# Cross-attention and FFN block on one core: pairwise bank maxima, rotation of later batches on POOL, maxima of two steps turned together

**Trace summary.** The page is one execution under the profiler, slowest core; times in us unless marked ns, Lnnn a source line. Parts: engine busy times, 40 slices in busy tenths (PEclk is TensorE's granted clock), DMA queues, the critical chain, the costliest instruction groups (busy, mean ns, idle before and its releaser), DMA issues.

```text
span 195.3 us, 6203 instructions
## 1 busy us (share of the span) xinstructions
PE 184.3 (94%) x2455; PEld 154.4 (79%) x2455; DVE 153.0 (78%) x347; ACT 107.9 (55%) x228; POOL 87.3 (45%) x167
## 2 busy tenths in 40 slices
...
GB/s 156 222 63 228 117 168 84 165 164 31 60 83 194 87 86 7 32 112 30 125 204 5 5 3 3 8 3 4 2 5 5 3 0 0 3 0 0 0 2 215
DMA packets 14245, 13.11 MB, mean 67 GB/s; under 512 B 2344, under 2 KB 13448, under 8 KB 14216
## 3 DMA queue, kind: packets, MB, share of 16 engines
...
...
## 4 chain that ended last, share of the span: by engine, by line
PE 82%; DMA 6%; DVE 6%; issue 2%; ACT 1%; SPq 1%; POOLq 0%; ACTq 0%; POOL 0%; DVEq 0%
PE ps L868 27%; PE ps L1029 15%; PE ps L988 14%; PE ps L902 13%; PE ps L893 7%; PE ps L862 5%; DMA qstack<-mT 3%; PE ps L931 2%; DVE mneg L769 2%; DMA x_sb<-in_x 2%; DMA qstack<-rotated_q 1%; ACT probs L649 1%; SPq L369 1%; DVE stats L687 1%; DVE by_cos_k L753 0%
## 5 line engine op out<-in xcount | busy, mean ns | idle before, releaser
L769 DVE TENSOR_REDUCE mneg<-ps 128x2 f32<-128x512 f32 x128 | 80.8, 677 | 7.5 <-PE ps L893 6.8
L649 ACT ACTIVATE probs<-ps 128x512 f32<-128x512 f32 x128 | 69.9, 593 | 24.7 <-PE ps L902 24.4
L902 PEld LDWEIGHTS ps<-qstack,kstack 32*128 32x128 f32 x576 | 34.3, 185 | 12.1 <-issue 10.6
L902 PE MATMUL ps<-qstack,kstack 32*128 32x128 f32 x576 | 42.4, 283 | 0.7 <-DMA qstack<-mT 0.6
L893 PE MATMUL ps<-kstack,qstack 32*128 32x256 f32 x288 | 35.6, 345 | 0.2 <-DMA qstack<-rotated_q 0.2
L988 PE MATMUL ps<-probs,vaug 128*32 128x128 f32 x1024 | 32.7, 275 | 0.7 <-ACT probs L649 0.4
L868 PE MATMUL ps<-x2nT,up 128*128 128x256 f32 x128 | 29.8, 383 | 0.6 <-DVE mneg L769 0.5
L1029 PE MATMUL ps<-down,trig 128*128 128x256 f32 x128 | 29.7, 383 | 0.0
L988 PEld LDWEIGHTS ps<-probs,vaug 128*32 128x32 f32 x1024 | 26.5, 110 | 3.1 <-issue 0.7
L553 POOL TENSOR_SCALAR mnat<-mneg 128x8 fp32r<-128x8 f32 x28 | 5.6, 202 | 51.8 <-DVE mneg L769 51.5
L868 PEld LDWEIGHTS ps<-x2nT,up 128*128 128x128 f32 x128 | 23.8, 190 | 4.1 <-DVE mneg L769 0.9
...
## 6 DMA issues: line engine op xcount, KB each, us to landing
...
```

What stands on the lines that cost most here:

```text
L649: act.activation(probs[M % NPROBS][:, i, :, :, :], bg(("ST", M, i))[:].rearrange("p (s t n) -> p s t n", s=2, t=T), ACT.Exp, scale=SCALE). ...
L769: emptied(dve.tensor_reduce(mneg[M % NNEG][:, i, :], bg(("S", M, i))[:].rearrange("p (s k) -> p s k", s=2), AX.X, ALU.max, negate=True), ( ...
L902: return pe.matmul(bg(("ST", M, i))[:, at:at + P], keys[:, tile(k)], queries, start=(s == 0 and k == 0), stop=(s == 1 and k == 1))
```

**Old kernel.**

| | before |
|---|---|
| timed executions, median of 3 | 197.28 us (196.78 to 197.56) |
| profiled execution | 197.1 us, span 195.3 us |
| busy: PE, DVE, ACT, POOL | 184.3, 153.0, 107.9, 87.3 us |
| TensorE clock, mean of the span | 0.995 of full speed |
| chain that ended last, by engine | PE 82%, DMA 6%, DVE 6%, issue 2%, ACT 1% |

**Reference program.**

```python
xn = layernorm(x)
q = rope(xn @ Wq, pos); k = rope(ctx @ Wk, pos); v = ctx @ Wv      # 32 heads of 8
w = softmax(q @ k.T / sqrt(8), axis=-1)                            # (4, 32, 256, 256)
x = x + (w @ v) @ Wout + bout
h = layernorm(x)
route = sum(top_k(h @ gate_w, 2))
y = square(relu(h @ up_w)) @ down_w + (h @ expert_w) * route
x = x + layernorm(y) * gamma + beta
```

**Modification.** Seven edits, made together. (1) One maximum covers the banks of two strips. (2) From step 4 on two steps share one mh, MT, aMT and sM, and the order of head groups in a query tile becomes 0, 2, 1, 3. (3) For batches 2 and 3 ScalarE copies the projected q and k out of PSUM (ev), and POOL makes the rotary products that VectorE made. (4) The last tile of y is made in two column halves in two banks, its statistics half by half, and VectorE adds epsilon for it. (5) S units give their banks back through a counter of the maxima. (6) All five order lists are new; fillers fall from 29 to 16, S units run up to 8 steps ahead of ST units instead of 6, and several small operations change engine (layer norm 1 of batch 3 to VectorE, reordering of Wq to ScalarE, squares from ten on VectorE and six on POOL to seven and nine). (7) The eight banks are one PSUM tensor.

```diff
 # PE_ORDER, a stretch of each
-B.12.18@7135 PV.4@2 B.14.20@6157 MT.7@4 W.0@0 MT.8@3 B.13.19@4217 PV.5@6 B.15.21@5023 B.16.22@7416
-id.3@2 MT.9@2 PV.6@5 B.17.23@0762 PV.7@4 B.18.24@3150 B.19.25@6724 MT.10@3 id.3@5 x2T.0@5 PV.8@1 B.20.26@0632
+id.3@2 MT.6@0 B.10.18@4523 B.9.17@1067 W.0@4 id.3@2 B.11.19@5023 B.12.20@1467 PV.4@0 B.13.21@4123 B.14.22@5067
+PV.5@4 MT.8@3 id.3@1 B.15.23@2501 B.16.24@3467 PV.6@2 B.17.25@4301 PV.7@5 B.19.27@2467 B.18.26@3501 V.2@4 x2T.0@7
...
-            return M // (T * NM), M // NM % T, M % NM
+            return M // (T * NM), M // NM % T, (0, 2, 1, 3)[M % NM]
...
+                        sp.dma_start(qstack[b][MROW::Q // 2, m::NM // 2, tile(t)].bitcast(f32),
+                                     mT[M // 2 % 2][:].bitcast(f32)).then_inc(m2_sent[M // 2 % 2], 16)
...
+                elif what in ("dK", "dQ"):
...
+                    pool.tensor_tensor(c, d, of(0), ALU.mult)
+                    pool.tensor_tensor(d, d, of(1), ALU.mult).then_inc(products_ready[job(e)], 1)
...
-                    of = mneg[M % NNEG][:]
-                    high, low = (mnat[M % 2][:, :, part, :] for part in range(2))
+                    of = mneg2[M // 2 % NNEG][:]
+                    high, low = (mnat[M // 2 % 2][:, :, part, :] for part in range(2))
...
+                elif what == "ev":
...
+                    copy(src, by_sin[e[1]][:, :, n], x_n(bg(src), n.stop - n.start))
...
-                    emptied(dve.tensor_reduce(mneg[M % NNEG][:, i, :],
-                                              bg(("S", M, i))[:].rearrange("p (s k) -> p s k", s=2),
-                                              AX.X, ALU.max, negate=True), ("S", M, i))
+                    first, second = BANK["S", M, strips.start], BANK["S", M, strips.stop - 1]
+                    two = banks[:, first:second + 1:second - first, :].rearrange("p b (s k) -> p b s k", s=2)
+                    dve.tensor_reduce(to, two, AX.X, ALU.max, negate=True).then_inc(rows_read, 1)
...
-                once(m_sent[M % 2], 16 * (M // 2 + 1))
+                if M < PLAIN:
+                    once(m_sent[M % 2], 16 * (M // 2 + 1))
+                else:
+                    once(m2_sent[M // 2 % 2], 16 * ((M - PLAIN) // 4 + 1))
...
-                        transposes(e, [(mnat[M % 2][:].rearrange("p i a s -> p (i a s)"), 4 * HG)])
+                        transposes(e, [(mnat[M // 2 % 2][:].rearrange("p i a s -> p (i a s)"), 8 * HG)])
...
+                    for to, c in parts_of_y(u):
+                        if what == "dna":
+                            begin(to)
+                        for f in range(2 * groups[0], 2 * groups[-1] + 2):
+                            ins = pe.matmul(bg(to)[:, c], inner[:, f, tile(u % T)], down[:, f, c],
+                                            start=(f == 0), stop=(f == FT - 1))
```

More of the change, by code:

```diff
@@ L7 @@
 PE_ORDER = """
[L8 to L12, removed]
@@ L18 @@
[L18 to L22, removed]
@@ L23 @@
[L23 to L26, removed]
+id.3@0 id.3@0 id.3@0 cT.0@0 id.3@1 id.3@1 id.3@1 id.3@1 TR.0@7 K.0@6 V.0@7 xT.0.0@0 xT.0.1@1 cT.1@2 TR.2@3 Q.0.0@0
@@ new lines @@
+cT.2@4 Q.0.1@5 V.1@6 TR.1@7 xT.1.0@0 K.1@1 id.3@2 TR.3@2 SS.0@4567 SS.1@0123 Q.1.0@7 MT.0@6 xT.2.0@4 SS.2@0156
+MT.1@4 Q.2.0@2 id.3@3 B.1.7@3401 B.2.8@5267 MT.2@4 id.3@0 K.2@0 MT.3@1 B.3.9@4623 xT.3.0@7 B.4.10@0145 PV.0@2
+B.5.11@3167 B.6.12@0245 PV.1@1 B.7.15@2367 B.8.16@0145 Q.3.0@3 MT.4@7 SS.6@0145 PV.2@7 PV.3@6 id.3@2 id.3@2 id.3@2
+id.3@2 MT.6@0 B.10.18@4523 B.9.17@1067 W.0@4 id.3@2 B.11.19@5023 B.12.20@1467 PV.4@0 B.13.21@4123 B.14.22@5067
+PV.5@4 MT.8@3 id.3@1 B.15.23@2501 B.16.24@3467 PV.6@2 B.17.25@4301 PV.7@5 B.19.27@2467 B.18.26@3501 V.2@4 x2T.0@7
@@ new lines @@
+MT.10@3 PV.8@6 B.20.28@5301 W.1@4 E.0@7 MT.12@5 B.21.29@2401 B.22.30@3567 PV.9@4 B.23.31@2501 B.24.32@3467 PV.10@2
+x2T.1@0 B.25.33@1345 B.26.34@2067 PV.11@3 B.27.35@0245 PV.12@1 B.28.36@3267 MT.14@1 up0.0@4 E.1@3 up1.0@1 cT.3@0
+B.29.37@6745 PV.13@1 B.30.38@6023 MT.16@4 up3.0@5 B.31.39@4201 PV.14@3 B.32.40@5267 B.33.41@4301 K.3@5 W.2@6 MT.18@7
+B.34.42@0123 PV.15@6 B.35.43@1745 B.36.44@0623 V.3@7 up2.0@1 dna.0@2 MT.20@3 B.37.45@0145 PV.17@6 PV.16@1
+B.38.46@0645 dnb.0 B.39.47@3045 B.40.48@1267 W.3@3 B.41.49@6701 PV.18@2 PV.19@3 B.42.50@4567 dna.1@0 x2T.2@1
@@ new lines @@
+B.44.52@3245 MT.22@1 dnb.1 x2T.3@7 B.43.51@6245 W.4@1 E.2@6 MT.24@5 B.45.53@4023 PV.21@5 PV.20@0 B.46.54@1423
+B.47.55@5067 E.3@4 B.48.56@1023 up1.1@5 up0.1@0 MT.26@2 B.49.57@3467 PV.22@5 PV.23@1 B.51.59@2467 B.50.58@3501
+up2.1@2 B.52.60@5367 up3.1@0 W.5@1 B.53.61@4523 PV.25@6 PV.24@7 B.55.63@1523 MT.28@0 dna.2@6 x2T.4@7 B.54.62@4201
+dnb.2 B.56.64@3401 TT.28@7256 PV.26@3 TT.29@4017 MT.30@3 dna.3@2 dnb.3 x2T.5@3 TT.30@4510 PV.27@2 PV.28@1 TT.31@6752
+up0.2@3 W.6@1 E.5@2 PV.30@0 PV.29@3 PV.31@0 up3.2@1 up1.2@0 up2.2@7 W.7@0 E.4@3 dna.5@4 dna.4@5 dnb.5 x2T.7@6
@@ L27 @@
+x2T.6@7 dnb.4 up3.3@1 up1.3@0 up0.3@6 up2.3@7 E.7@6 dna.6@0 E.6@7 dnb.6 dna.7@12 dnb.7
 """
 DVE_ORDER = """
[L29 to L42, removed]
@@ L43 @@
-bn2.6 yg.2 sq1.2 sq2.2 sq3.2 dW.7 bn2.7 dE.5 bn3.3 nm2.7 fin.2 dy.4 sq1.3 bn3.4 yg.3 yg.4 sq3.3 dE.6 fin.3 fin.4
-dy.5 bn3.5 yg.5 dE.7 dy.6 bn3.6 yg.6 fin.5 fin.6 dy.7 bn3.7 yg.7 fin.7
+ang bn1.0.1 bn1.0.0 bn1.1.0 nm1.0.1 nm1.0.0 dK.k.0 pad.k.0 nm1.1.0 dQ.q.0.0 pad.q.0.0 dQ.q.0.1 bn1.2.0 bn1.3.0
+dK.k.1 rd.0.1 rd.0.0 rd.1.0 rd.1.1 dQ.q.1.0 rd.2.0 rd.2.1 rd.3.1 rd.3.0 nm1.3.0 rd.4.1 rd.4.0 pT.0 rd.5.1 rd.5.0
+pT.1 rd.7.1 rd.7.0 rd.6.1 rd.6.0 pT.2 pT.3 do.0 rd.8.0 rd.8.1 dW.0 rd.9.1 rd.9.0 pT.4 rd.10.1 rd.10.0 pT.5 bn2.0
@@ new lines @@
+rd.11.1 rd.11.0 pT.6 rd.12.1 pT.7 rd.13.1 rd.12.0 do.1 rd.13.0 dW.1 bn2.1 dE.0 pT.8 rd.14.1 rd.14.0 pT.9 rd.15.1
+rd.15.0 pT.10 rd.16.1 rd.16.0 pT.11 rd.17.1 pT.12 rd.17.0 do.2 dE.1 rd.18.1 sq1.0 pT.13 rd.18.0 rd.19.1 pT.14
+rd.19.0 rd.20.1 dW.2 rd.20.0 pT.15 rd.21.0 rd.21.1 bn2.2 do.3 lo.k.3 rd.22.1 pT.17 nm2.2 rd.22.0 pT.16 dy.0 rd.23.0
+dW.3 rd.23.1 rd.24.1 bn2.3 pT.19 nm2.3 pT.18 rd.24.0 rd.25.0 do.4 rd.25.1 dy.1 dW.4 rd.26.1 pT.21 dE.2 bn3.1 pT.20
+rd.26.0 rd.27.0 rd.27.1 dE.3 yg.1 bn3.0 rd.28.1 pT.22 pT.23 rd.29.1 rd.28.0 bn2.4 do.5 rd.29.0 yg.0 dW.5 rd.30.1
@@ L45 @@
+sq2.1 pT.25 rd.31.1 pT.24 fin.0 rd.30.0 dy.2 fin.1 rd.31.0 pT.26 bn3.2 bn2.5 yg.2 nm2.5 dy.3 pT.27 do.6 pT.28 pT.30
+pT.29 dW.6 dE.5 pT.31 bn2.6 sq0.2 bn3.3 do.7 dW.7 sq3.2 nm2.6 dE.4 bn2.7 sq2.2 nm2.7 sq1.3 sq0.3 yg.3 fin.2 fin.3
+dy.5 bn3.5 yg.5 dy.4 bn3.4 dE.6 dE.7 yg.4 fin.4 dy.6 bn3.6 yg.6 fin.5 fin.6 dy.7 bn3.7 yg.7 fin.7
 """
 ACT_ORDER = """
-ldx.0.0 ldpos probe ldwq ldc.1 ldx.2.0 sin.0 acT.0 aTR.0 axT.0.0 sin.1 axT.0.1 stackk.0 sc.q.0.0.7 acT.1 ldexpert.0
-hi.k.0 aV.0 aTR.2 hi.q.0.1 sc.q.0.1.0 sc.k.0.3 axT.1.0 aTR.1 exptab sc.q.0.1.5 sc.q.0.1.4 aMT.0 sc.k.0.5 aMT.1 aV.1
@@ L49 @@
[L49 to L63, removed]
+ldpos ldx.1.0 ldx.0.0 probe stackk.0 acT.0 ldc.1 sin.0 sin.1 aTR.0 ldx.2.0 wpermq axT.0.0 acT.1 axT.0.1 aV.0 hi.k.0
@@ new lines @@
+aTR.2 sc.q.0.0.7 aV.1 aTR.1 hi.q.0.1 acT.2 axT.1.0 aTR.3 sc.q.0.1.5 exptab lddown.1 sc.q.0.1.0 aMT.0 axT.2.0 aMT.1
+ev.q.2.0 hi.q.1.0 ex.0.1 ex.0.0 ex.0.3 aMT.2 ex.0.2 ev.k.2 aMT.3 ex.1.0 ex.1.1 axT.3.0 ex.1.3 ex.1.2 hi.k.1 ex.2.1
+ex.2.3 ex.2.0 ex.2.2 sc.q.1.0.3 ex.3.1 sc.k.1.3 ex.3.2 ex.3.3 sc.k.1.2 aMT.4 ex.3.0 ev.q.3.0 hi.q.2.0 ldup.1 aMT.6
+ex.4.2 ex.4.3 ex.4.1 ex.4.0 ex.5.1 ex.5.3 ex.5.2 ex.5.0 ex.6.0 ex.6.1 ex.6.3 ex.6.2 aMT.8 hi.k.2 ex.7.0 ex.7.3
+ex.7.2 ex.7.1 ex.8.0 ex.8.1 sc.q.2.0.1 ex.9.1 ex.8.3 ex.8.2 aMT.10 aV.2 ex.9.0 ax2.0 ex.9.2 sc.k.2.3 ex.9.3 hi.q.3.0
@@ new lines @@
+aMT.12 aE.0 ex.10.1 ex.10.0 ex.10.3 ex.10.2 ex.11.0 ex.11.1 ex.11.2 ex.11.3 ax2.1 ex.12.1 ex.12.3 ex.12.2 ex.12.0
+ex.13.1 ex.13.2 aMT.14 aup0.0 ex.13.3 ex.13.0 aE.1 aup1.0 ex.14.0 acT.3 ex.14.3 sc.q.3.0.5 aMT.16 ex.14.2 ex.14.1
+aup3.0 ex.15.1 ex.15.0 ex.15.2 ex.16.1 sc.q.3.0.1 ex.15.3 ex.16.0 ev.k.3 ex.16.3 aMT.18 ex.16.2 ex.17.1 ex.17.0
+hi.k.3 sc.q.3.0.2 ex.17.2 aup2.0 sc.k.3.2 ex.17.3 ex.18.1 ex.18.0 sc.q.3.0.3 aMT.20 sc.k.3.4 ex.18.2 ex.18.3
+sc.k.3.5 aV.3 ex.19.0 ex.19.2 ex.19.1 ex.19.3 ex.20.1 ex.20.0 ex.20.2 ex.20.3 ax2.2 ex.21.3 aMT.22 ex.21.0 ex.21.1
@@ new lines @@
+ex.21.2 aMT.24 ex.22.1 ex.22.0 ax2.3 aE.2 ex.22.3 ex.22.2 ex.23.1 ex.23.0 ex.23.3 aE.3 aup1.1 aMT.26 ex.23.2 ex.24.1
+ex.24.0 aup0.1 ex.25.0 ex.24.3 ex.24.2 aup2.1 ex.25.1 ex.25.2 ex.25.3 ex.26.1 ex.26.0 aup3.1 aMT.28 ex.27.0 ex.26.2
+ax2.4 ex.26.3 ex.27.1 ex.27.2 ex.27.3 ex.28.0 ex.28.1 aMT.30 ex.29.0 ex.28.2 ex.29.2 ex.29.1 ex.28.3 ex.29.3 ex.30.2
+ex.30.1 ax2.5 ex.31.3 ex.31.2 ex.30.0 aup0.2 ex.30.3 ex.31.0 ex.31.1 aup1.2 aup2.2 aup3.2 ax2.7 ax2.6 aup1.3 aE.4
+aup3.3 aup0.3 aE.5 aup2.3 aE.6 aE.7
@@ L64 @@
 """
 POOL_ORDER = """
[L66 to L70, removed]
@@ L71 @@
-rs3.3 rs2.7 rs3.2 x2b.6 sq0.3 x2b.5 x2b.7 rs3.4 sq2.3 rs3.5 rs3.6 rs3.7
+ident stackk.1 vconst.0 vconst.1 rs1.0.1 wpermk rs1.0.0 rs1.1.0 stackq.0 stackq.1 pad.q.0.1 lo.q.0.1 rs1.2.0 nm1.2.0
+lo.k.0 rs1.3.0 pad.q.1.0 pad.k.1 lo.q.1.0 dQ.q.2.0 dK.k.2 pad.q.2.0 mh.4 xb.0 lo.k.1 pad.k.2 mh.6 stackq.2 lo.q.2.0
```

(100 more changed lines are left out.)

84 lines of the change are left out of this document (52 added, 32 removed).

**Effect.** The edit cost 2.2% of the run time.

The changed kernel is slower: 203.19 us median of four executions (200.47 to 203.90) against 197.22 us (196.78 to 197.56). The ratio is 1.0215, with a 95% interval of 1.0169 to 1.0261; executions over 1.5% above the fastest of their kernel (two of the four here) are left out of every ratio, while the medians have all. The profiled execution took 202.61 us, its span 200.8 us, at a mean clock of 0.965.

What follows compares the result with a forecast made beforehand. The prediction took TensorE and VectorE together, plus the maxima's round trip, to set the middle. About 5 to 6 us of gain on the path, less 0.5 us for collisions, gave 192.0 us, likeliest between 188.0 and 196.0.

Steps and rivals of the forecast that it cites:

- The sum: Whole kernel: gains counted on the path, about 5 to 6 us, less 0.5 us for a new order's collisions.
- the collisions of a new order: Whole kernel: clashes from the new order of operations, a deduction of 0.5 us from the gain.
- the gain counted on the path: TensorE's chain and the tail: fewer transposes, fillers and waits plus a shorter tail, about 5 to 6 us.
- The relief of VectorE: Attention stretch: 64 merged maxima save 9 us, eight rotary products leaving about 5 us; worth only what lies on the path.
- Transposes, fillers and waits: TensorE's path: 14 fewer transposes of maxima 1.5 us, 13 fewer fillers 2 us, fewer waits for maxima 1.5 to 2 us.
- waits for maxima: TensorE, a handful after 80 us, like 0.70 us at 115 us: waits for single maxima go, 1.5 to 2 us.
- the wait for a transfer of maxima: Path at 55 us: 3.37 us left as is; half as many transfers, but a pair's first step waits for its second.
- the fillers: TensorE: 13 fewer, 39 transposes, 4.3 us, half credited because they stood where TensorE would have waited, 2 us.
- The shorter tail: End of the kernel: the split last tile shortens the tail by an estimated 0.4 us.
- The way to a slower kernel: POOL, full at 30 to 40 us, delays first pairs; TensorE waits 2 us more at 40 and 55 us; 199 us.

**Why the prediction was wrong.**

Forecast were 192.0 us, from 188 to 196, and a faster kernel with 82%; measured were 203.19 us.

**The main cause.** The new lists bring TensorE to the first down product of the FFN four microseconds sooner, at 95.4 us instead of 99.5, but the last 256 KB of the down weights still go out at 95 us, behind a copy of keys that waits for their rotation on POOL. TensorE idles 3.70 us, and afterwards runs 6 us at half clock (0.51). With this one load moved ahead in its queue and nothing else changed, the kernel took 196.25 us, 6.94 less (5.9 by the ratios to the kernel before), and came out under the kernel before (0.9916 of it). With the load left late and the wait filled with idle transposes it took 200.30 us. From the first down product to the end of the span the changed kernel took 101.69 us and this one 98.96 us, so 2.7 us of the loss are the clock's, beside the 3.70 us of the wait. With the batch-3 keys rotated on VectorE again and the load left in its place it took 197.57 us, though single executions reached 203.44 us, so the longer rotation on POOL is part of the same cause. That moving the product is the other part rests on the traces; no run moved it back.

**The step that failed.** The sum took 0.5 us for the collisions of a new order. In one place they cost 5.9 to 6.9 us. The term had been set without looking at the issue times of the loads that the moved products need. The kernel before showed the risk: its last piece of the weights went out at 95.53 us for a product at 99.47 us, a margin spent by moving the product. A second part of the sum was too large: with the load moved the kernel still took 196.25 us, 4.25 us over the forecast, so the gain counted on the path fell short by about that.

**The relief of VectorE.** The sum said 9 us of VectorE's time saved by merged maxima, and it measured 8.8 (1216 against 2 x 677 ns). That it pays only where it lies on the path was right: VectorE's idle time ahead of the maxima, ended by TensorE, rose from 6.8 to 21.9 us, and was still 15.9 us with the late load moved ahead.

**Transposes, fillers and waits, 5 to 5.5 us together.** Too large. With the load moved, the ten executions lay between 194.44 us at a mean clock of 0.999 and 198.48 us at 0.973; even the best is only 2.7 us under the kernel before. In the profile with the load moved TensorE's waits for maxima, credited with 1.5 to 2 us, did fall from 1.7 to 0.4 us. But its waits for exponentials, which the sum did not have, rose from 0.4 to 2.1 us, and the wait for a transfer of maxima, credited with no change, from 0.6 to 1.6 us. In the changed kernel the first pair's transfer kept TensorE waiting 1.58 us at 43.7 us, and its clock was 0.61 from 46 to 50 us. With three loads moved away from that transfer as well, the kernel took 194.58 us, which is not clear of the noise around 196.25, and TensorE waited 1.02 us for a later transfer instead. What the fillers, credited with 2 us, and the transposes gave by themselves was not measured.

**The shorter tail, 0.4 us.** Right: from the start of the last addition of y to the start of VectorE's last operation it is 1.75 us (196.11 to 197.86), against 2.21 us before (190.21 to 192.42).

**The way to a slower kernel.** It was named as POOL being too full, with late first pairs and waits of TensorE of 2 us more at 40 and 55 us, at 199 us. The first pair was late (the 1.58 us at 43.7 us), but POOL was not the reason: it stood idle 2.48 us, waiting for the maxima, ahead of the split of that pair. POOL's slower rotation did its harm 50 us later, through a load queued behind its result.
